# A graph layer and eight experts on one core: one index and one fetch per tile for the first expert of a loop, counts reordered, broadcasts behind its rows

## The chip, the core and the metric

The kernel runs on one core of a Trainium2 chip. Its engines are TensorE (PE in the profile: matmuls and transposes), VectorE (DVE), ScalarE (ACT), GpSimd (POOL, which issues the indexed transfers) and SyncE (SP, which issues all others); 16 DMA engines move the data. The metric is the time on the device in microseconds. The kernel before takes 855.9 us, the median of 3 runs from 855.1 to 855.96.

## The reference

Two residual blocks act on x, 1354 rows of 512 values in float32.

```python
x = x + (adj @ (layernorm(x) @ gnn_w) + gnn_bias)      # adj is 1354 x 1354
x = x + ffn(layernorm(x))

def ffn(z):                                            # 2 loops over the same weights
    for _ in range(2):
        zn = rmsnorm(z, norm_w)
        combine = combine_weights(zn)                  # [tokens, 8]
        h = silu(einsum('td,efd->tef', zn, w1))        # 8 experts, 512 -> 1024
        y = einsum('tef,edf->ted', h, w2)              # 1024 -> 512
        z = z + einsum('ted,te->td', y, combine)
    return z
```

`combine_weights` takes 4 macro logits and 4 x 2 micro logits for each token, keeps the best 2 of 4 groups, and of each the better one of 2 experts. So a token uses 2 of 8 experts, and all other entries of combine are zero.

## The kernel before

The 1354 tokens are padded to 11 tiles of 128. Products in float32 are made from a high and a low part of each operand (float32r), three matmuls for one. First comes the graph layer, then for each loop L in (0, 1) the routing, and then the experts e = 0 to 7, numbered k = 8 L + e over both loops.

An expert works on the tokens that chose it, three tiles of 128 slots (M = 3); what exceeds 384 tokens is done in an overflow loop. Which token stands in a slot is found by counting. `route_a` (L890) makes from the logits of a group of tiles a mask of chosen experts. The 11 tiles form four groups, of 3, 3, 3 and 2 tiles (NQ = 4). `running` (L699) has TensorE multiply the mask with a triangle of ones: L706 gives running counts of expert 0 alone, the same number on all partitions, in a bank of its own for each group; L714 gives running counts of all eight experts, always in the same bank, xt_ps[:, 1], so it waits until VectorE has taken those of the group before (semaphore `counts_taken`). On VectorE `take_e0` (L922) counts for each slot how many running counts of expert 0 are at most the slot's number, one instruction (L929) for each of the three tiles of slots; after the last group that number is the token's index. `found` (L914) turns it into the index `idx` (one instruction for all three tiles) and the limited index `idx_out`. `take_counts` (L936) adds the carry to the counts of all experts and puts them into CT. SyncE stores CT to DRAM (L384), loads the totals (L386) and broadcasts the counts of experts 1, 0 and 2 to all 128 partitions (L389); from these, later experts are searched by `find` (L1094). The count of expert 1 is searched between the blocks of expert 0.

GpSimd waits for `idx` and fetches the rows of z, 513 values each (the last is the reciprocal root), with one indexed transfer for each tile (`gather`, L424, called in L448). VectorE scales a fetched tile (L1076), TensorE turns it (`turn_x`, L760), ScalarE takes the high part and VectorE the low one (`x_lo`), and the first matmul of the expert (L798) waits for all three tiles. `turn_x` of tile 2 uses the bank of tile 0 and so waits for its low part.

The order on each engine is the order in which the code is written. In the first loop the routing of a group stands between the graph layer's tiles. In the second loop TensorE does nothing else: L773 goes over the tiles, `turn_z` of tile i, `logits` of tile i - 1, and `running` of a group where L780 says. Before that loop's fetches GpSimd also waits until the 11 columns of reciprocal roots (L382) have been stored.

Of the kernel before, what the change touches and what calls it, by code (L numbers as in the profile page):

```python
# [22 lines left out]
def adj_ffn_program(nc, N, x, adj_t, gnn_w, gnn_b, norm_w, w_route, w1, w2, out):  # L23
# [21 lines left out]
    with ExitStack() as ctx:  # L45
# [176 lines left out]
        s_e0 = sem("counts_of_first_expert")  # L222
        s_cum = sem("counts_of_all_experts")
        s_ct = sem("counts_taken")
        s_idx = sem("tokens_found")
        s_exi = sem("exponents_ready")
        s_exo = sem("exponentials_made")
# [68 lines left out]
        def _(sp):  # L296
# [75 lines left out]
            for L in range(LOOPS):  # L372
                if L > 0:
                    sp.wait_ge(s_zadd, 16 * M * E)
                    for i in range(n_tiles):
                        sp.dma_start(z_in[:, i * D:(i + 1) * D], zg[L][i * P:(i + 1) * P, 0:D]
                                     ).then_inc(s_zin[i], 16)
                    for q, tiles in enumerate(groups):
                        sp.wait_ge(s_rr, q + 1)
                        for i in tiles:  # L380
                            n = n_tiles * L + i
                            sp.dma_start(zg[L][i * P:(i + 1) * P, D:D + 1], rrms[:, n:n + 1]).then_inc(s_rst, 16)  # L382
                sp.wait_ge(s_ct, NQ * (L + 1))
                sp.dma_start(ct[L], CT[:]).then_inc(s_ctst, 16)  # L384
                sp.wait_ge(s_ctst, 16 * (L + 1))
                sp.dma_start(total[:], ct[L][:, TOK - 1:TOK].rearrange("e o -> o e")).then_inc(s_tot, 16)  # L386

                def load_counts(e):
                    sp.dma_start(cb[:, e % 3, :], ct[L][e].partition_broadcast(P)).then_inc(s_cb[e % 3], 16)  # L389

                for e in (1, 0, 2):
                    load_counts(e)
                if L == 0:
                    store_sum(n_tiles - 1)
                sp.wait_ge(s_wts, L + 1)
                sp.dma_start(wt[L][0:TOK, :].rearrange("(i p) e -> p i e", p=P), wts[:]).then_inc(s_wst, 16)
                for e in range(E):
                    k = E * L + e
                    if k + 1 < E * LOOPS:
                        for c in range(CH):  # L400
                            sp.wait_ge(s_w2l, CH * k + c + 1)
                            load_w2(k + 1, c)
                    if 1 <= e and e + 2 < E:
                        sp.wait_ge(s_yt, M * (k - 1) + 1)
                        load_counts(e + 2)
                    if k + 2 < E * LOOPS:
                        for c in range(CH):
                            sp.wait_ge(s_w1l, CH * (k + 1) + c + 1)
                            load_w1(k + 2, c)
# [12 lines left out]
        def _(pool):  # L422
# [15 lines left out]
            for L in range(LOOPS):  # L438
# [4 lines left out]
                    pool.wait_ge(s_padz, 16 * (2 * PADS + 3))  # L443
                else:
                    pool.wait_ge(s_rst, 16 * n_tiles)
                pool.wait_ge(s_idx, first + 1)
                for t in range(M):
                    gather(xin[:, t, :], zg[L], token(first, t), s_xin[t])  # L448
                pool.wait_ge(s_wst, 16 * (L + 1))
                for t in range(M):  # L450
# [209 lines left out]
        def _(pe):  # L660
# [38 lines left out]
            def running(L, q):  # L699

                tiles = groups[q]
                nt = len(tiles)
                pe.wait_ge(s_mask, NQ * L + q + 1)
                for t, i in enumerate(tiles):
                    n = rows_of(i)
                    m = pe.matmul(e0_counts(q)[:, t * P:nt * P], mask[0:n, i, 0:1].broadcast_to([n, P]),  # L706
                                  upto[0:n, 0:(nt - t) * P], start=(t == 0), stop=(t == nt - 1),
                                  skip_group_check=True)
                m.then_inc(s_e0, 1)
                if NQ * L + q > 0:  # L710
                    pe.wait_ge(s_ct, NQ * L + q)
                for t, i in enumerate(tiles):
                    n = rows_of(i)
                    m = pe.matmul(xt_ps[0:E, 1, t * P:nt * P], mask[0:n, i, :], upto[0:n, 0:(nt - t) * P],  # L714
                                  start=(t == 0), stop=(t == nt - 1), skip_group_check=True)
                m.then_inc(s_cum, 1)
# [22 lines left out]
            for i in range(n_tiles):  # L739
                pe.wait_ge(s_adjl, i + 1)  # L740
                if i >= 2:
                    pe.wait_ge(s_x1, i - 1)

                def between():
                    if i >= 1:
                        turn_z(i - 1)
                    for q, tiles in enumerate(groups):
                        if i == tiles[-1] + 2:
                            running(0, q)

                product(y_ps[:, i % 2, :],
                        [([adj[i % 2][h][:, j * P:(j + 1) * P] for h in range(2)],
                          [sup[h][:, j * D:(j + 1) * D] for h in range(2)]) for j in range(n_tiles)], s_conv, between)
                if i >= 1:
                    logits(i - 1)
            turn_z(n_tiles - 1)
            logits(n_tiles - 1)
            running(0, NQ - 1)

            def turn_x(k, t):  # L760
                pe.wait_ge(s_sc, M * k + t + 1)
# [7 lines left out]
            for L in range(LOOPS):  # L769
                first = E * L  # L770
                if L > 0:
                    pe.wait_ge(s_yt, M * first)
                    for i in range(n_tiles + 1):  # L773
# [3 lines left out]
                        if i >= 1:  # L777
                            logits(n - 1)
                        for q, tiles in enumerate(groups):
                            if i == min(tiles[-1] + 4, n_tiles) and q < NQ - 1:  # L780
                                running(L, q)
                    running(L, NQ - 1)
                for t in range(M):
                    turn_x(first, t)
                for e in range(E):
# [67 lines left out]
        def _(dve):  # L853
# [36 lines left out]
            def route_a(L, q):  # L890
# [20 lines left out]
                    scalar=2.0, in1=pick[:, t_, :, :].rearrange("p t g k -> p (t g) k"),  # L911
                    op0=ALU.is_lt, op1=ALU.mult).then_inc(s_mask, 1)

            def found(k, counts):  # L914

                step(dve.scalar_tensor_tensor(out=spill[:], in0=counts, scalar=float(TOK),
# [5 lines left out]
            def take_e0(L, q):  # L922
# [5 lines left out]
                for t in range(M):  # L928
                    ins = dve.tensor_scalar(junk[:, t, 0:n], src, mine[:, t:t + 1],  # L929
                                            0.0 if q == 0 else cnt[:, q - 1, t:t + 1], ALU.is_le, ALU.add,  # L930
                                            accum_out=cnt[:, q, t:t + 1])
                if q + 1 < NQ:
                    ins = dve.tensor_tensor(left[:, q + 1, :], mine, bc(src[:, n - 1:n], [P, M]), ALU.subtract)
                step(ins)

            def take_counts(L, q):  # L936
                n = len(groups[q]) * P
# [176 lines left out]
            for L in range(LOOPS):  # L1114
                first = E * L
                if L > 0:
                    for c in range(CH):
                        w2_lo(first, c)
                    for q in range(NQ):
                        tiles = groups[q]  # L1120
                        if q >= 2:
                            take_e0(L, q - 2)
                            take_counts(L, q - 2)
                        route_a(L, q)
                        n = n_tiles * L + tiles[0]
                        dve.wait_ge(s_rms, n + len(tiles))
                        dve.reciprocal(rrms[:, n:n + len(tiles)], rms[:, n:n + len(tiles)]).then_inc(s_rr, 1)
                    take_e0(L, NQ - 2)
                    take_counts(L, NQ - 2)
                else:  # L1130
                    route_a(L, NQ - 1)
                take_e0(L, NQ - 1)
                found(first, cnt[:, NQ - 1, :])
                take_counts(L, NQ - 1)
                exponents(L)
                if L == 0:
# [102 lines left out]
```

## Time and profile before

| | before |
|---|---|
| median of 3 runs | 855.9 us |
| the profiled execution | 857.25 us |
| its span | 855.4 us |
| TensorE matmul busy | 768.0 us, 90% |
| VectorE busy | 527.1 us, 62% |
| ScalarE busy | 341.9 us, 40% |
| GpSimd busy | 243.2 us, 28% |
| mean DMA rate | 158 GB/s |
| chain that ended last | PE 76%, DVE 12%, issue 4%, DMA 3% |
| the fetched rows in that chain (xin<-z_rows,idx) | 2% |

The busy times say how full an engine is over the whole span. The chain is followed back from the last instruction, at each step to what released it; only time in it can move the end. TensorE's granted clock was 0.50 of full speed (the lower level) from 161 to 185.5 us and from 471 to 527 us; these stretches hold the routing's end in the first loop and the routing in the second.

### The profile page before, as it was taken

The page shows a single profiled execution, that of the slowest core. Times are in us where ns is not written, and L with a number is a line of the kernel's source. Part 1 is how long each engine was busy: PE and PEld are TensorE (multiplying, and loading weights), DVE is VectorE, ACT ScalarE, POOL GpSimd, SP SyncE. Part 2 cuts the span into 40 slices and gives each one's busy share as a digit, 9 for nine tenths or more (in the row PEclk, how much of TensorE's full clock was granted, in tenths as well). Part 3 has the DMA queues.
Part 4 walks back from the last instruction along what each step waited for, and adds up shares of the span by engine and source line. Part 5 has one row for each costly group of instructions (what it writes and reads, how often), then busy time and mean ns, then how long its engine had stood idle before and what let it go on. Part 6 is the DMA issues. An engine that isn't in the chain of part 4 may idle for free.

```text
span 855.4 us, 10784 instructions
## 1 busy us (share of the span) xinstructions
PE 768.0 (90%) x3851; PEld 679.6 (79%) x3851; DVE 527.1 (62%) x956; ACT 341.9 (40%) x602; POOL 243.2 (28%) x177
## 2 busy tenths in 40 slices
PE   5999999369999999999995957999993999999995
PEld 4778788268989989889894946798993989889894
DVE  6846875558668677686653254776864147686641
ACT  4424433424445436444362432444541225444350
POOL 0000000105374463644625010515433012432502
PEclk9999999669999999999998556999996599999998
DMA  7755465617887977879758311856672045666213
GB/s 240 148 192 197 173 212 181 220 58 241 187 184 214 211 204 178 191 237 194 174 149 172 125 32 57 250 142 161 194 185 88 2 122 146 182 207 168 52 26 37
DMA packets 56669, 135.51 MB, mean 158 GB/s; under 512 B 13888, under 2 KB 13888, under 8 KB 56592
## 3 DMA queue, kind: packets, MB, share of 16 engines
q1 hardware_dynamic: 40592, 102.27, 35.3%
q0 software_dynamic: 16000, 32.23, 22.7%
q8 instruction: 46, 0.75, 0.4%
q14 instruction: 31, 0.25, 0.1%
HBM read 104.13 MB, written 30.35 MB: 157 GB/s over the span
## 4 chain that ended last, share of the span: by engine, by line
PE 76%; DVE 12%; issue 4%; DMA 3%; ACT 2%; DVEq 1%; POOL 1%; POOLq 0%; ACTq 0%
PE h_ps L798 10%; PE h_ps L800 10%; PE h_ps L799 10%; PE y_ps L843 8%; PE y_ps L841 8%; PE y_ps L842 8%; PE xt_ps L663 4%; DVE W L863 4%; PE y_ps L668 4%; PE y_ps L670 4%; PE y_ps L669 4%; PE h_ps L695 2%; DMA xin<-z_rows,idx 2%; DVE hT L863 1%; DVE xin L1076 1%
## 5 line engine op out<-in xcount | busy, mean ns | idle before, releaser
L798 PE MATMUL h_ps<-area,W 128*128 128x384 f32 x512 | 173.5, 339 | 2.9 <-issue 2.9
L799 PE MATMUL h_ps<-area,W 128*128 128x384 f32 x512 | 173.2, 338 | 0.0
L800 PE MATMUL h_ps<-area,W 128*128 128x384 f32 x512 | 173.0, 338 | 0.0
L863 DVE TENSOR_TENSOR W<-raw,W 128x1024 fp32r<-128x1024 f32 (+1 forms) x132 | 156.9, 1203 | 19.2 <-ACT W L499 19.2
L499 ACT CAST W<-raw 128x1024 fp32r<-128x1024 f32 (+1 forms) x132 | 130.1, 1035 | 80.9 <-PE y_ps L843 78.9
L424 POOL DMA_INDIRECT xin<-z_rows,idx x48 | 61.1, 1274 | 338.0 <-DVE idx L918 328.0
L841 PE MATMUL y_ps<-W,hT 128*128 128x512 f32 x384 | 152.0, 396 | 2.0 <-issue 2.0
L843 PE MATMUL y_ps<-W,hT 128*128 128x512 f32 x384 | 150.2, 391 | 0.0
L842 PE MATMUL y_ps<-W,hT 128*128 128x512 f32 x384 | 149.8, 390 | 0.0
L428 POOL DMA_INDIRECT out<-y_out,idx_out x48 | 78.1, 1628 | 131.2 <-DMA out<-y_out,idx_out 80.7
L563 ACT ACTIVATE tmp<-h_ps 128x384 f32<-128x384 f32 x128 | 63.0, 492 | 120.8 <-PE h_ps L800 120.2
L863 DVE TENSOR_TENSOR hT<-tmp,hT 128x384 fp32r<-128x384 f32 x128 | 71.2, 557 | 59.4 <-ACT hT L564 59.2
L798 PEld LDWEIGHTS h_ps<-area,W 128*128 128x128 f32 x512 | 97.7, 191 | 4.2 <-issue 3.6
L799 PEld LDWEIGHTS h_ps<-area,W 128*128 128x128 f32 x512 | 97.7, 191 | 0.5
L800 PEld LDWEIGHTS h_ps<-area,W 128*128 128x128 f32 x512 | 97.7, 191 | 0.0
L1111 DVE TENSOR_SCALAR y_out<-y_ps,wsel 128x512 f32<-128x512 f32 x48 | 35.9, 748 | 95.9 <-PE y_ps L843 95.8
L842 PEld LDWEIGHTS y_ps<-W,hT 128*128 128x128 f32 x384 | 72.2, 188 | 16.3 <-issue 2.2
L843 PEld LDWEIGHTS y_ps<-W,hT 128*128 128x128 f32 x384 | 72.1, 188 | 15.4
L841 PEld LDWEIGHTS y_ps<-W,hT 128*128 128x128 f32 x384 | 72.2, 188 | 13.8
L499 ACT CAST area<-xt_ps 128x512 fp32r<-128x512 f32 x49 | 27.4, 588 | 134.7 <-PE xt_ps L663 134.7
L424 POOL DMA_INDIRECT wsel<-combine,idx x48 | 57.2, 1191 | 66.5 <-DMA combine<-wts 52.5
L1097 DVE TENSOR_SCALAR_CACHE_REDUCE junk<-cb,slot_f 128x1408 f16<-128x1408 f16 x42 | 70.3, 1673 | 0.0
(163 smaller groups left out, 984.9 us busy)
## 6 DMA issues: line engine op xcount, KB each, us to landing
raw<-w SPq DMA_DIRECT2D x128, 512.0 KB, 5.3
raw<-adj_t SPq DMA_DIRECT2D x11, 704.0 KB, 4.3
z_rows<-zbuf SPq DMA_DIRECT2D x22, 256.5 KB, 3.5
cb<-counts SPq DMA_DIRECT2D x16, 352.0 KB, 5.7
raw<-x SPq DMA_DIRECT2D x11, 256.0 KB, 3.1
half<-x SPq DMA_DIRECT2D x11, 256.0 KB, 2.6
out<-half SPq DMA_DIRECT2D x11, 256.0 KB, 3.9
hT<-z_rows SPq DMA_DIRECT2D x11, 256.0 KB, 5.8
```

The lines of the kernel that those rows point to most:

```text
L424: pool.indirect_dma_start(dst, None, rows, bass.IndirectOffsetOnAxis(ap=index, axis=0)).then_inc(ready, 16)
L428: pool.indirect_dma_start(rows, bass.IndirectOffsetOnAxis(ap=index, axis=0), src, None, compute_op=ALU.add).then_inc(ready, 16)
L499: act.copy(dst, src).then_inc(ready, 1)
L563: act.activation(tmp[:, fb % 2, :], h_ps[:, fb % 3, 0:MT], ACT.Silu)
L798: pe.matmul(dst, w1_part(0, kd, fb), xT[0][:, kd, :], start=(kd == 0), stop=False)
L799: pe.matmul(dst, w1_part(0, kd, fb), xT[1][:, kd, :], start=False, stop=False)
L800: mm = pe.matmul(dst, w1_part(1, kd, fb), xT[0][:, kd, :], start=False, stop=(kd == KD - 1))
L841: pe.matmul(dst, ah, w2_part(0, kf), start=(kf == 0), stop=False)
L842: pe.matmul(dst, ah, w2_part(1, kf), start=False, stop=False)
L843: mm = pe.matmul(dst, al, w2_part(0, kf), start=False, stop=(kf == KF - 1))
L863: dve.tensor_tensor(dst, src, hi.bitcast(F32), ALU.subtract).then_inc(ready, 1)
L1097: ins = dve.tensor_scalar(junk[:, t, :], cb[:, k % E % 3, :], slot_f[:, t:t + 1], 0.0, ALU.is_le, ALU.add, accum_out=cnt[:, 0, t:t + 1])
```

## The change

For expert 0 of each loop `take_e0` of the last group makes an index for each tile as soon as that tile's count is done (`found_e0`), and GpSimd fetches tile by tile on a new semaphore. SyncE waits for all three fetched tiles before it issues the broadcasts. `running` is split: `running_all` does the counts of all experts. In the second loop `running` of the groups stands earlier, the third group's expert-0 counts ahead of the last logits, and its counts of all experts behind the fourth group's expert-0 counts; VectorE takes counts in an order that follows.

```diff
@@ SyncE
+                for t in range(M):
+                    sp.wait_ge(s_xin[t], 16 * (E * L + 1))
                 for e in (1, 0, 2):
                     load_counts(e)
@@ GpSimd
-                pool.wait_ge(s_idx, first + 1)
                 for t in range(M):
+                    pool.wait_ge(s_idx0, M * L + t + 1)
                     gather(xin[:, t, :], zg[L], token(first, t), s_xin[t])
@@ TensorE, running
                 m.then_inc(s_e0, 1)
+
+            def running_all(L, q):
+                tiles = groups[q]
+                nt = len(tiles)
                 if NQ * L + q > 0:
                     pe.wait_ge(s_ct, NQ * L + q)
@@ TensorE, first loop
                         if i == tiles[-1] + 2:
                             running(0, q)
+                            running_all(0, q)
...
             running(0, NQ - 1)
+            running_all(0, NQ - 1)
@@ TensorE, second loop
                         for q, tiles in enumerate(groups):
-                            if i == min(tiles[-1] + 4, n_tiles) and q < NQ - 1:
+                            if i == tiles[-1] + (2 if q == NQ - 2 else 3):
                                 running(L, q)
+                                if q < NQ - 2:
+                                    running_all(L, q)
                     running(L, NQ - 1)
+                    running_all(L, NQ - 2)
+                    running_all(L, NQ - 1)
@@ VectorE
+            def found_e0(k, t):
+
+                step(dve.scalar_tensor_tensor(out=spill[:, t:t + 1], in0=cnt[:, NQ - 1, t:t + 1], scalar=float(TOK),
+                                              in1=slot_f[:, t:t + 1], op0=ALU.is_ge, op1=ALU.mult))
+                dve.tensor_tensor(idx[:, k % 3, t:t + 1], cnt[:, NQ - 1, t:t + 1], spill[:, t:t + 1], ALU.add
+                                  ).then_inc(s_idx0, 1)
@@ VectorE, take_e0
+                    if q + 1 == NQ:
+                        step(ins)
+                        found_e0(E * L, t)
                 if q + 1 < NQ:
                     ins = dve.tensor_tensor(left[:, q + 1, :], mine, bc(src[:, n - 1:n], [P, M]), ALU.subtract)
-                step(ins)
+                    step(ins)
+                else:
+                    dve.wait_ge(s_idx0, M * (L + 1))
+                    dve.tensor_scalar(idx_out[:, E * L % 3, :], idx[:, E * L % 3, :], pad_row[:, 0:1], None, ALU.min
+                                      ).then_inc(s_idx, 1)
@@ VectorE, second loop
                         tiles = groups[q]
+                        if q >= 1:
+                            take_e0(L, q - 1)
                         if q >= 2:
-                            take_e0(L, q - 2)
                             take_counts(L, q - 2)
                         route_a(L, q)
...
-                    take_e0(L, NQ - 2)
-                    take_counts(L, NQ - 2)
                 else:
                     route_a(L, NQ - 1)
                 take_e0(L, NQ - 1)
-                found(first, cnt[:, NQ - 1, :])
+                if L > 0:
+                    take_counts(L, NQ - 2)
                 take_counts(L, NQ - 1)
                 exponents(L)
```

TensorE in the second loop, before, from the logits of tile 7 on. L663 turns a tile, L695 are logits, L706 are expert 0's counts, L714 the counts of all experts; z_loaded9 marks the turn of tile 9.

```order
L695 MATMUL h_ps<-wrn,zT 128x12 [waits zT_copied]
L695 MATMUL h_ps<-wrn,zT 128x12 x3
L663 MATMUL y_ps<-ident,hT 128x128 [waits zT_copied,z_loaded9]
L663 MATMUL y_ps<-ident,hT 128x128 x3
L695 MATMUL h_ps<-wrn,zT 128x12 [waits zT_copied]
L695 MATMUL h_ps<-wrn,zT 128x12 x3
L706 MATMUL h_ps<-upto,mask 128x384 [waits mask_made]
L706 MATMUL h_ps<-upto,mask 128x256
L706 MATMUL h_ps<-upto,mask 128x128
L714 MATMUL xt_ps<-upto,mask 8x384 [waits counts_taken]
```

The same place in the changed kernel, again from the logits of tile 7 on. L666, L698, L709 and L721 are the lines that were L663, L695, L706 and L714.

```order
L698 MATMUL h_ps<-wrn,zT 128x12 [waits zT_copied]
L698 MATMUL h_ps<-wrn,zT 128x12 x3
L709 MATMUL h_ps<-upto,mask 128x384 [waits mask_made]
L709 MATMUL h_ps<-upto,mask 128x256
L709 MATMUL h_ps<-upto,mask 128x128
L721 MATMUL xt_ps<-upto,mask 8x384 [waits counts_taken]
L721 MATMUL xt_ps<-upto,mask 8x256
L721 MATMUL xt_ps<-upto,mask 8x128
L666 MATMUL y_ps<-ident,hT 128x128 [waits zT_copied,z_loaded9]
L666 MATMUL y_ps<-ident,hT 128x128 x3
L698 MATMUL h_ps<-wrn,zT 128x12 [waits zT_copied]
```

The second group's counts of both kinds have moved ahead of the turn of tile 9 and the logits of tile 8.

VectorE at the end of the second loop's routing, before: from the last mask (L908) to the last index (L918). L929 are the counts by slot, L943 takes the counts of all experts.

```order
L908 SCALAR_TENSOR_TENSOR mask<-rank,pick 128x16 [waits vector_steps]
L1127 RECIPROCAL rrms<-rms 128x2 [waits rms_made]
L929 TENSOR_SCALAR junk,cnt<-h_ps,left,cnt 128x384 [waits counts_of_first_expert]
L929 TENSOR_SCALAR junk,cnt<-h_ps,left,cnt 128x384 x2
L933 TENSOR_TENSOR left<-left,h_ps 128x3
L943 TENSOR_SCALAR CT<-xt_ps,carry 8x384 [waits counts_of_all_experts,vector_steps]
L944 TENSOR_TENSOR carry<-xt_ps,carry 8x1
L929 TENSOR_SCALAR junk,cnt<-lg_ps,left,cnt 128x256 [waits vector_steps,counts_of_first_expert]
L929 TENSOR_SCALAR junk,cnt<-lg_ps,left,cnt 128x256 x2
L916 SCALAR_TENSOR_TENSOR spill<-cnt,slot_f 128x3 [waits vector_steps]
L918 TENSOR_TENSOR idx<-cnt,spill 128x3 [waits vector_steps]
```

The same place in the changed kernel, where L921 makes the mask, L949 counts by slot, L931 makes an index and L970 takes counts of all experts.

```order
L921 SCALAR_TENSOR_TENSOR mask<-rank,pick 128x16 [waits vector_steps]
L1155 RECIPROCAL rrms<-rms 128x2 [waits rms_made]
L949 TENSOR_SCALAR junk,cnt<-lg_ps,left,cnt 128x256 [waits counts_of_first_expert]
L929 SCALAR_TENSOR_TENSOR spill<-cnt,slot_f 128x1 [waits vector_steps]
L931 TENSOR_TENSOR idx<-cnt,spill 128x1 [waits vector_steps]
...
L960 TENSOR_SCALAR idx_out<-idx,pad_row 128x3 [waits tokens_of_first_expert_found]
L970 TENSOR_SCALAR CT<-xt_ps,carry 8x384 [waits counts_of_all_experts]
L971 TENSOR_TENSOR carry<-xt_ps,carry 8x1
L970 TENSOR_SCALAR CT<-xt_ps,carry 8x256 [waits vector_steps,counts_of_all_experts]
```

The third group's counts by slot now stand ahead of this piece, before the last logits are copied, and both takings of counts of all experts stand behind the last index.

## Rows read from the trace of the kernel before

**Rows 1.** Chain that ended last, whole span, both seams: start us, us, what.

```profile
167.44 8.51 DMA xin<-z_rows,idx
...
511.09 7.08 DMA xin<-z_rows,idx
```

**Rows 2.** Timeline, first loop's seam: start us, us, engine, line, operation, [idle before <-releaser].

```profile
159.86 0.18 DVE L896 COPY lg<-lg_ps 128x24 f32<-128x24 f32 x1 [1.59 <-PE lg_ps L695]
...
161.81 0.54 DVE L929 TENSOR_SCALAR_CACHE_REDUCE junk<-lg_ps,left,cnt 128x256 f16<-128x256 f32 x1 [0.60 <-PE lg_ps L706]
...
163.53 0.16 DVE L918 TENSOR_TENSOR idx<-cnt,spill 128x3 uint32<-128x3 f32 x1
...
164.61 1.24 POOL L424 DMA_INDIRECT xin<-z_rows,idx  x1 [163.23 <-DVE idx L918]
...
166.91 1.39 SPq L389 DMA_DIRECT2D cb<-counts  x3
...
175.97 0.75 DVE L1076 SCALAR_TENSOR_TENSOR xin<-xin,w_norm 128x512 f32<-128x512 f32 x1 [3.45 <-DMA xin<-z_rows,idx]
...
180.01 0.66 PE L798 MATMUL h_ps<-area,W 128*128 128x384 f32 x1 [1.45 <-issue]
```

**Rows 3.** Line L424, three fetches one by one: issue ns and start, landing us.

```profile
L424 POOL DMA_INDIRECT xin<-z_rows,idx x1: 954/954/954, 167.4 to 167.4; - x1
...
DMA to landing us min/median/max: 8.5/8.5/8.5
...
L424 POOL DMA_INDIRECT xin<-z_rows,idx x1: 1019/1019/1019, 508.5 to 508.5; - x1
...
DMA to landing us min/median/max: 3.4/3.4/3.4
...
L424 POOL DMA_INDIRECT xin<-z_rows,idx x1: 948/948/948, 544.1 to 544.1; - x1
...
DMA to landing us min/median/max: 4.0/4.0/4.0
```

**Rows 4.** Chain that ended last, second loop's routing around tile 8.

```profile
493.48 0.94 PE y_ps L663 x4
494.43 1.51 PE h_ps L695 x8
495.94 0.65 PE h_ps L706 x3
496.58 0.73 PE xt_ps L714 x3
```

**Rows 5.** Timeline, end of the second loop's routing.

```profile
501.62 0.18 DVE L896 COPY lg<-lg_ps 128x24 f32<-128x24 f32 x1 [1.55 <-PE lg_ps L695]
...
502.97 0.66 DVE L929 TENSOR_SCALAR_CACHE_REDUCE junk<-h_ps,left,cnt 128x384 f16<-128x384 f32 x1
...
505.72 0.48 PE L714 MATMUL xt_ps<-upto,mask 128*8 128x256 bf16 x2 [2.19 <-DVEq L945]
...
507.48 0.16 DVE L918 TENSOR_TENSOR idx<-cnt,spill 128x3 uint32<-128x3 f32 x1
...
508.48 1.02 POOL L424 DMA_INDIRECT xin<-z_rows,idx  x1 [41.35 <-DVE idx L918]
508.50 0.31 DVE L949 TENSOR_TENSOR lg<-lg,rrms 128x132 f32<-128x132 f32 x1
...
518.19 0.75 DVE L1076 SCALAR_TENSOR_TENSOR xin<-xin,w_norm 128x512 f32<-128x512 f32 x1 [2.92 <-DMA xin<-z_rows,idx]
```

**Rows 6.** Page, part 6, two kinds of store: count, KB each, landing us.

```profile
z_rows<-zbuf SPq DMA_DIRECT2D x22, 256.5 KB, 3.5
...
z_rows<-rrms SPq DMA_DIRECT2D x11, 0.5 KB, 1.5
```

**Rows 7.** Timeline, the search for expert 1 in the second loop.

```profile
534.78 1.67 DVE L1097 TENSOR_SCALAR_CACHE_REDUCE junk<-cb,slot_f 128x1408 f16<-128x1408 f16 x1
```

**Rows 8.** Timeline of GpSimd, a fetch of a later expert.

```profile
306.92 1.83 POOL L424 DMA_INDIRECT xin<-z_rows,idx  x1 [0.31 <-issue]
```

More of the change, by code:

```diff
@@ L224, in adj_ffn_program @@
         s_ct = sem("counts_taken")
+        s_idx0 = sem("tokens_of_first_expert_found")
         s_idx = sem("tokens_found")
```

## The prediction

> **What bounds the kernel now.** The page's shares of the chain come first: TensorE carries 76% of it, so most of the run is matmuls that this change leaves alone. The chain of waits in order of time then shows where it is not TensorE. At the start of each of the two loops one piece is by far the longest: the third fetch of rows for expert 0, 8.51 us in the first loop and 7.08 in the second [rows 1]. The timeline of the first seam [rows 2] says what surrounds it: expert 0's counts start on VectorE at 161.81, all three index columns come from one instruction at 163.53, GpSimd issues the first fetch at 164.61 and the third at 167.44, and SyncE issues three broadcasts of counts (352 KB each) from 166.91, before the third fetch. The rows are scaled at 175.97 and the first matmul of the expert starts at 180.01. So each seam ends on the third fetch, and 4.04 us follow it (scaling, turning, splitting, first wait). The second loop ends in the same instructions behind its scaling at 518.19 [rows 5], and I take the same 4.04 for them.
>
> The landings say why the third is late [rows 3]. With the broadcasts beside it, the third fetch took 8.5 us from issue to landing. The first fetch of the second loop, ahead of the broadcasts, took 3.4. Of three back-to-back fetches of the same size for a later expert, in a stretch with no broadcast, the third took 4.0.
>
> **The change, first loop.** Each tile now gets its own last count, spill and index, and its own fetch.
> The first count starts at 161.81. A count with its accumulator takes 0.55, and spill and index about 0.20 each by the distance to the index row, so the first index is finished near 162.76, not at 163.69: 0.93 earlier. GpSimd started 0.92 after the index began to be usable (163.69 to 164.61), hence now at 163.68. It also waits for the last rows of z to be stored; their stores are issued 158.3 to 158.7 and such a store takes 3.5 (median) [rows 6], so they are there by about 162.2, or, with a slow one, near 163. I take 163.8. The third fetch came 2.83 behind the first (164.61 to 167.44), and the other two indices are ready every 0.91 us, faster than fetches are issued, so it goes out at 166.6.
> Landing: bounds 3.4 (a fetch alone) and 4.5 (half a microsecond above the 4.0 row, for an unlucky neighbour); the far bound is that nothing improves, 8.5, which is a rival below. I take 3.7 to 3.8, between the two quiet rows. The rows are then scaled at 170.4 instead of 175.97: **5.6 earlier**, of which 0.8 is the earlier index and 4.8 the absence of the broadcasts. Bounds 4.7 and 6.0.
> What could be late next there: VectorE issues nine small instructions where there were three, so expert counts, exponents and the last sum slip by 0.94. The first scaling then could start near 167.5, as the first fetch lands at 167.4; ScalarE's table load and the first turn end within 0.1 us of each other near 169.4. Neither reaches 170.4. The matmul starts 4.04 later, at 174.4.
>
> **The broadcasts.** SyncE holds them until all three fetches have landed, about 170.4, so they land by about 179 if they take the 8.5 of the slowest transfer in [rows 3]. Behind them in its queue stand one store of the sum and the store of the weights of tokens, which waits for VectorE until far into expert 0. The counts of expert 1 are first read by the search at 534.78 in the second loop [rows 7], which is released by expert 0's own blocks: 12.5 us behind a matmul at 522.2. With broadcasts issued about 516.4 and that search near 533 there are over 16 us for them, so this wait costs nothing; if it had no cover, each microsecond of landing beyond 16 would stand in the sum. The totals for the table are loaded ahead of it.
>
> **The change, second loop.** Here the order of TensorE's work also changes, and this is the part that costs. Each tile of z is a turn and its logits, 0.94 + 1.51 us, with TensorE in the chain throughout [rows 4]. Counts of the second group (0.65 for expert 0, 0.73 for all experts) stood behind the logits of tile 8; now they stand ahead of them: +1.38 for these logits. Worse, the counts for all experts share one bank, so the second group's may only be written when VectorE has taken the first group's. VectorE now takes those after expert 0's counts of the second group, which TensorE has only just made. In the old trace the same sequence is there for the third group: counts start at 502.97, are followed by taking CT, and TensorE is released at 505.72 (2.75 us, and its row says that it sat idle for VectorE) [rows 5]. So TensorE stands about 2.8 to 2.9 us, in the middle of the logits. Queued behind it are the logits of tiles 8 to 10. Logits of tile 8 end at 495.94 + 4.3 = 500.2.
> Then one tile (2.45) and the third group's expert-0 counts (0.65): 503.3 to 503.4. VectorE takes these and the second group's counts of all experts, 2.75 us, and at 506.15 starts on the last group, instead of 501.62. But nothing of another group is now behind it: from copying the logits to the first count were 1.95 us in the first loop (159.86 to 161.81), so 508.1; first index 0.95 later, 509.05; GpSimd 0.9 later, **509.95 instead of 508.48, 1.5 late**. Storing the root column to the rows takes 1.5 [rows 6] and starts when VectorE has it, 507.6, on SyncE with two issues: 509.5, just ahead of GpSimd.
> Third fetch: 2.6 behind the first (508.48 to 511.09), 512.55, lands at 516.35 instead of 518.19: **1.8 earlier**, bounds 1.0 (4.5) and 2.2 (3.4).
> Is VectorE itself late there? Its third index is done near 510.9, then two takings of counts with TensorE's in between (about 2.1), then exponents (five instructions, the first 0.31, about 1.0 in all): 514.2. First scaling from 514.2, turn, split, and the third turn near 517.5, equal to what the third fetch gives. So below 3.4 us of landing nothing more is won here; above, the fetch decides.
>
> **Sum.** 5.6 + 1.8 = 7.4 us. After the first matmul of an expert everything (VectorE's counts, token weights, loads of weights) is released by that expert's own work, so the gain is carried. The profiled execution took 857.25 (span 855.4 and 1.85 around it), which becomes 849.85. It was 1.35 above the median of 855.9; for the median the forecast is **848.5**. The granted clock is 0.50 in both seams and rises some 5 us into expert 0; with shorter gaps it could rise one microsecond sooner or later, which at half speed is about 0.5 us each.
>
> By the Trainium skill, page "DMA: Bandwidth & Descriptors", section "Anatomy of one DMA — SWDGE (gpsimd) path", a transfer of this kind costs about 2.0 us and its bytes at 436 GB/s: 2.6 for 128 rows of 2052 bytes. Estimated by that page, a fetch would land 3.55 after issue, and the sum would be 7.8 in place of 7.4.
> Issuing can be slower too: while VectorE subtracts two tiles in SBUF, one fetch took 1.83 to issue [rows 8] against 0.95 to 1.24 in the seams. If the now later exponents did this to the last fetch in both loops, it would cost 2 x 0.9, which the range takes in. The skill's page "SBUF — State Buffer", section "Who interferes with whom", has a VectorE instruction with two inputs in SBUF keep GpSimd from reading there until it has ended. Estimated by that page, with the 0.31 of the first exponent instruction [rows 5] as the whole wait in each loop, the sum would be 6.8; the 1.83 row agrees that such neighbours slow an issue.
>
> **Rivals.**
> A. The second loop gives nothing: TensorE's standing time and the broken-up tail of VectorE take 3 to 4 us, not 1.5, or the fetch waits for the root column. For it: the slack at 509.5 and at 514.2 is small. Against it: each duration is from the same instructions. Then only 5.6 minus up to 1.5 is left: 850.3 to 851.8.
> B. The fetches are late by themselves (three queued behind each other), not by the broadcasts. For it: in both loops second and third were slower in turn. Against it: 4.0 for a third one in a quiet stretch. Then the first loop wins 0.8 and the second loses 1.5: 856.6, no measurable change.
> C. Slower: the same as B, but with TensorE's wait behind the second group costing more than one taking of counts. Its place is the count matmul of all experts behind tile 7. Every microsecond there is a microsecond for the second seam. If the third landings stay at 8.5 and 7.1, it decides from 3.9 us of standing instead of 2.9; at 5 us the time is 855.9 + 0.7 + 2.1 = 858.7. With landings at 3.8 it would need over 10 us, which no wait of VectorE in this stretch suggests.
> D. The held broadcasts delay expert 1's search. It needs them to land over 16 us after issue; the slowest transfer of [rows 3] took 8.5. Then up to all is given back: 854 to 856.
>
> **How the numbers follow.** Forecast case 0.74 (its own range 846.5 to 850.3), A 0.13, B 0.07, C 0.03, D 0.03. The range to hold 8 in 10 reaches from 846.0 (both bounds at their best, an earlier clock) over A to 852.0. A measurement of this kernel tells 0.2%, 1.7 us, from no change. Faster by more than that: forecast, A and some of D, 0.89. Within: B and part of D, 0.07. Slower: C and what I have not seen, 0.04.
>
> **What would show it.** First loop: the third fetch issued near 166.6, landing in 3.4 to 4.0, and the matmul at 174.4. Broadcasts issued near 170.5 and no wait at expert 1's search. Second loop: TensorE idle for about 2.9 us before the second group's counts of all experts; the first fetch at about 510, later than now; the third landing in 3.4 to 4.0; first matmul some 1.8 earlier relative to the loop's start. I am wrong if the third landing stays over 6 us, if TensorE's idle there is over 4 us, or if expert 0 gives the gain back.

## The result, and the profile after

The changed kernel takes 851.84 us (median of 6 runs, 849.04 to 852.48), the kernel before 855.57 beside it: ratio 0.9951, 95% interval 0.9935 to 0.9967. Two more measurements of the same program, each beside its own runs of the kernel before, gave 0.9927 (0.9911 to 0.9943) and 0.9943 (0.9924 to 0.9963). So the gain is 3.7 to 6.0 us by the difference of medians. The profiled execution took 851.79 with a span of 850.0, against 857.25 and 855.4.

The chain of waits of the changed kernel (start us, us, what), its two third fetches, against [rows 1]:

```profile
167.91 3.86 DMA xin<-z_rows,idx
...
509.59 3.63 DMA xin<-z_rows,idx
```

8.51 and 7.08 us have become 3.86 and 3.63. The timeline of the changed kernel, both seams (start us, us, engine, line, operation, idle before and who ended it), answers [rows 2] and [rows 5]:

```profile
161.37 0.18 DVE L909 COPY lg<-lg_ps 128x24 f32<-128x24 f32 x1 [1.59 <-PE lg_ps L698]
...
165.18 1.14 POOL L427 DMA_INDIRECT xin<-z_rows,idx  x1 [163.81 <-DVE idx L931]
...
167.91 1.32 POOL L427 DMA_INDIRECT xin<-z_rows,idx  x1 [0.30 <-issue]
...
171.80 0.75 DVE L1103 SCALAR_TENSOR_TENSOR xin<-xin,w_norm 128x512 f32<-128x512 f32 x1 [0.76 <-DMA xin<-z_rows,idx]
171.86 1.30 SPq L390 DMA_DIRECT2D cb<-counts  x3
...
175.83 0.66 PE L811 MATMUL h_ps<-area,W 128*128 128x384 f32 x1 [1.45 <-issue]
...
467.67 1.09 PE L666 MATMUL xt_ps<-ident,hT 128*128 128x128 f32 x4 [11.82 <-issue]
...
493.44 0.80 PE L721 MATMUL xt_ps<-upto,mask 128*8 128x384 bf16 x3 [2.81 <-DVEq L972]
...
502.75 0.18 DVE L909 COPY lg<-lg_ps 128x24 f32<-128x24 f32 x1
...
504.21 0.80 SPq L383 DMA_DIRECT2D z_rows<-rrms  x2
...
505.48 0.16 DVE L931 TENSOR_TENSOR idx<-cnt,spill 128x1 uint32<-128x1 f32 x1
...
506.97 1.02 POOL L427 DMA_INDIRECT xin<-z_rows,idx  x1 [43.90 <-DVE idx L931]
...
513.24 0.75 DVE L1103 SCALAR_TENSOR_TENSOR xin<-xin,w_norm 128x512 f32<-128x512 f32 x1 [0.67 <-DMA xin<-z_rows,idx]
...
517.28 0.66 PE L811 MATMUL h_ps<-area,W 128*128 128x384 f32 x1 [1.45 <-issue]
```

The two ends of the second loop's seam in the kernel before:

```profile
471.18 1.09 PE L663 MATMUL xt_ps<-ident,hT 128*128 128x128 f32 x4 [11.28 <-issue]
...
522.23 0.66 PE L798 MATMUL h_ps<-area,W 128*128 128x384 f32 x1 [1.45 <-issue]
```

Absolute times don't compare here, since the two executions differ ahead of the change: the first loop's last logits are copied at 161.37, and at 159.86 before. So I measure each seam from its own start. Seam 1 runs from that copy to the first matmul of expert 0: 175.83 - 161.37 = 14.46 us, before 20.15. Seam 2 runs from the first turn of the second loop to the first matmul of expert 0 there: 517.28 - 467.67 = 49.61, before 522.23 - 471.18 = 51.05. Together 7.1 us less. Around them the changed execution was 1.5 slower at its start, 0.7 slower between the seams and 0.4 faster behind them, which leaves the 5.4 between the two spans.

Seam 2 also has a loss in it: TensorE's idle time of 2.81 before the second group's counts of all experts (L721). No such idle time stands there in the kernel before.

### The profile page after: what moved, and what is told of

It is laid out like the page before. It is cut to its first block, busy times and chain, and to the rows that moved or that the text cites. A ratio compares the mean times of both kernels' runs of the same rounds, so it can differ in the third digit from the quotient of the medians.

```text
span 850.0 us, 10794 instructions
## 1 busy us (share of the span) xinstructions
PE 768.0 (90%) x3851; PEld 679.7 (80%) x3851; DVE 528.5 (62%) x964; ACT 342.4 (40%) x602; POOL 246.8 (29%) x177
## 4 chain that ended last, share of the span: by engine, by line
PE 77%; DVE 12%; issue 4%; DMA 2%; ACT 2%; POOL 1%; DVEq 1%; ACTq 0%; POOLq 0%; SPq 0%
PE h_ps L811 10%; PE h_ps L813 10%; PE h_ps L812 10%; PE y_ps L854 8%; PE y_ps L856 8%; PE y_ps L855 8%; PE xt_ps L666 5%; DVE W L876 4%; PE y_ps L671 4%; PE y_ps L673 4%; PE y_ps L672 4%; PE h_ps L698 2%; DVE hT L876 1%; DVE xin L1103 1%; DMA xin<-z_rows,idx 1%
```

## The experiments

All times are medians; each ratio is to runs of the kernel before on the same chip in the same group (856.77, 856.74 and 856.44 us for the three groups of experiments, 855.57 beside the first profile of the changed kernel). Seams are in microseconds, read from one profile of each kernel.

| kernel | median us | ratio, 95% interval | seam 1 | seam 2 |
|---|---|---|---|---|
| before, first profile | 855.57 | | 20.15 | 51.05 |
| before_again | 857.47 | 1.001, 0.9995 to 1.0025 | 20.27 | 50.47 |
| changed, first profile | 851.84 | 0.9951, 0.9935 to 0.9967 | 14.46 | 49.61 |
| after_again | 850.71 | 0.9927, 0.9911 to 0.9943 | 14.52 | 49.80 |
| after_third | 850.88 | 0.9943, 0.9924 to 0.9963 | 14.42 | 49.82 |
| order_only | 856.17 | 0.9983, 0.9967 to 0.9999 | 19.59 | 50.53 |
| hold_only | 850.44 | 0.9929, 0.9906 to 0.9952 | 15.38 | 47.68 |
| hold_first | 855.11 | 0.998, 0.9966 to 0.9995 | 19.16 | 50.93 |
| one_early | 852.63 | 0.9953, 0.9935 to 0.9971 | 16.61 | 48.91 |
| tiles_only | 848.79 | 0.9901, 0.9882 to 0.9921 | 14.38 | 48.58 |
| no_hold | 851.96 | 0.9948, 0.993 to 0.9967 | 14.40 | 49.79 |
| hold_tiles | 847.98 | 0.9895, 0.9877 to 0.9913 | 15.03 | 47.59 |
| no_stand | 847.92 | 0.9894, 0.9877 to 0.9911 | 14.80 | 46.53 |
| no_stand_no_hold | 848.16 | 0.99, 0.988 to 0.992 | 14.53 | 47.63 |

In seam 2 of tiles_only and of no_stand_no_hold 1.7 and 1.1 us are waits of TensorE for a tile of z to be loaded; of the others only order_only has one, of 0.2.

**How much a kernel moves by itself.** before_again is the kernel before with nothing changed.

> The kernel before, unchanged, to see how far its own runs and its own profile move. Theory T (the change gives what the two seams show, 5.7 and 1.4 us, and the start of the program and the start of the second loop vary by 0.5 to 1.5 us from run to run): 855.6 and a ratio of 1.000, and a second profile whose first loop's last logits are copied 0.5 to 1.5 us away from the 159.86 of the first profile. Rival R (the changed kernel loses 1.5 us at its start for a reason of its own): the second profile copies them at 159.9 again.

The ratio is 1.001. The copy stood at 158.59, 1.3 ahead of the first profile, with the seams the same within 0.6. So the start moves by over a microsecond from run to run, and rival R's exact repeat at 159.9 did not come. (The two profiles of before are still the first and the fourth earliest of 14, which I come back to below.)

**The hold alone.** To the kernel before:

```diff
+                for t in range(M):
+                    sp.wait_ge(s_xin[t], 16 * (E * L + 1))
                 for e in (1, 0, 2):
```

> Before, with the broadcasts held until the first expert's three fetches have landed, nothing else. Theory T (the third fetch is late because of the broadcasts): third landing 3.6 to 4.0 in both loops instead of 8.5 and 7.1, so 4.6 and 3.3 us less, 847.7, which beats the changed kernel. Rival B (three fetches queued behind each other are late by themselves): landings stay, 855.6. Rival D (held broadcasts delay something later): landings improve, but expert 0 takes longer, 850 to 855.

Theory T holds for the fetches: the third ones landed 3.8 and 3.7 us after issue, and seams 1 and 2 became 4.8 and 3.1 shorter than the mean of the two profiles of the kernel before. Rival B falls. The time fell by 6.3, less than the 7.9 of the seams, and lies 2.7 above the 847.7 that I named.

**Index and fetch per tile alone.** The changed kernel without the hold and with the old order of both engines in the second loop (the edit is the reverse of those hunks).

> Index and fetch per tile only: no hold, order of the second loop as before. Theory T: the first fetch is issued 0.9 earlier and the broadcasts 0.9 later, so the third fetch meets them 1.8 us later: issued at 166.5 of the old time, broadcasts at 167.8; it lands 4.5 to 6 after issue in both loops, and 3 to 5 us are won in the first and 2 to 4 in the second: 848 to 851. Rival B: 0.9 in each loop, 853.8.

It gained 8.0, the upper end. The mechanism missed: I expected the third fetch to be slowed less, to 4.5 to 6, and it landed after 3.8 and 3.7, as if alone, though nothing held the broadcasts. From the timeline of tiles_only in the first seam:

```profile
168.53 1.32 POOL L425 DMA_INDIRECT xin<-z_rows,idx  x1 [0.30 <-issue]
...
170.13 1.39 SPq L390 DMA_DIRECT2D cb<-counts  x3
...
172.33 0.75 DVE L1099 SCALAR_TENSOR_TENSOR xin<-xin,w_norm 128x512 f32<-128x512 f32 x1 [0.77 <-DMA xin<-z_rows,idx]
```

The fetches go out earlier and VectorE takes the counts later, so the broadcasts fall 1.60 us behind the third fetch by themselves, and they no longer touch it.

**The new order alone.** `running` split and moved, VectorE's order with it; one index for all tiles, no hold.

> The new order of the second loop's counts only, one index for all tiles, no hold. Theory T: TensorE stands 2.8 us behind the second group's counts, the first fetch is issued 2.8 later relative to the loop's start (1.5 to 2.0 with the index per tile, and 0.9 more without); counts of all experts are stored 1.2 later relative to that fetch, so the third fetch is slowed less, 1 to 2 us: 856.5 to 857.5. Rival O (the order helps): under 855.

The mechanism came as expected and its price was hidden. In seam 2 of order_only:

```profile
497.41 0.80 PE L718 MATMUL xt_ps<-upto,mask 128*8 128x384 bf16 x3 [2.82 <-DVEq L955]
...
511.38 1.02 POOL L424 DMA_INDIRECT xin<-z_rows,idx  x1 [44.06 <-DVE idx L928]
...
513.99 0.94 POOL L424 DMA_INDIRECT xin<-z_rows,idx  x1 [0.30 <-issue]
...
515.53 1.39 SPq L389 DMA_DIRECT2D cb<-counts  x3
```

TensorE stands (sits idle) for 2.82, and the first fetch is issued 40.02 us after the first turn (471.36) instead of 37.30, 2.7 late. But the counts are stored later still: the broadcasts are 1.54 behind the third fetch, which landed after 3.8, where the two profiles of the kernel before have 7.1 and 6.5. That gave back the 2.7. The time is 856.17, ratio just below 1, and not the 856.5 to 857.5 that I expected.

**The hold taken out of the changed kernel.**

```diff
-                for t in range(M):
-                    sp.wait_ge(s_xin[t], 16 * (E * L + 1))
                 for e in (1, 0, 2):
```

> The changed kernel without the wait that holds the broadcasts. Theory T: in the first loop they go out near 169.7 instead of 171.9, 1.8 behind the third fetch's issue at 167.9, which then lands after 5 to 6.5 instead of 3.9; in the second they go out at 512.5 anyhow, 0.7 before the fetch lands, at most 0.3 us lost. 853 to 854.5. Rival B: 851.8.

Here I was wrong on the mechanism: with the broadcasts 1.52 behind (167.75 against 166.23) the fetch landed in 3.8, not in 5 to 6.5, and both seams are those of the changed kernel, 14.40 and 49.79. The time, 851.96 where I expected 853 to 854.5, is 1.3 above after_again in the same group, and the intervals of the ratios overlap. By the seams the hold is worth nothing beside an index per tile. Beside tiles_only, which differs from no_hold in the second loop's order alone, it also shows what that order costs: 848.79 (ratio 0.9901) against 851.96 (0.9948), with intervals that don't overlap.

**Where the price begins.** To the kernel before, a hold for the first fetch only, which puts the broadcasts between the two cases above.

```diff
+                sp.wait_ge(s_xin[0], 16 * (E * L + 1))
                 for e in (1, 0, 2):
```

> Before, with the broadcasts held only until the first of the three fetches has landed: they go out 0.8 to 1.1 behind the third fetch's issue (before: 0.4 to 0.6 ahead of it; without the hold in the changed kernel 1.5 behind, where it lands in 3.8). Theory T (a fetch is slowed only while its own descriptors are still to be written or just behind): landing 3.8 to 4.5, the seams as with the full hold, 15.4 and 47.7, about 850. Rival S (any overlap of transfers slows): landing 6 to 7, seams 2 to 3 us longer than with the full hold each, 854.

Rival S had the numbers, theory T did not. The row of the third fetch in seam 1 by itself:

```profile
L425 POOL DMA_INDIRECT xin<-z_rows,idx x1: 953/953/953, 168.0 to 168.0; - x1
...
DMA to landing us min/median/max: 7.5/7.5/7.5
```

The broadcasts went out at 168.69, 0.73 behind the issue at 167.96, and still the fetch took 7.5; in seam 2, 0.81 behind, it was scaled 7.0 after issue. The second fetch, 2.0 ahead of them, took 3.4. The cause that rival S gave, any overlap, doesn't hold: the third fetches of tiles_only and no_hold were also under way when the broadcasts went out, 1.5 to 1.6 behind, and were not slowed. For a third fetch 0.8 behind costs nearly as much as 0.5 ahead.

**How much of it.** One of three broadcasts as before, two held.

```diff
-                for e in (1, 0, 2):
+                load_counts(1)
+                for t in range(M):
+                    sp.wait_ge(s_xin[t], 16 * (E * L + 1))
+                for e in (0, 2):
                     load_counts(e)
```

> Before, with one of the three broadcasts (352 KB) issued as before, 0.5 ahead of the third fetch, and the other two held until the fetches have landed. Theory T (bytes ahead in the engines' queues decide): the third landing 4.5 to 5.5, about 1.2 us above 3.7 (352 KB at 300 GB/s), so 3.5 us of the first seam's 4.8 and 2.2 of the second's 3.3 are won: about 851. Rival S2 (one broadcast ahead is as bad as three): 8 and 6.5 to 7, 856.

As theory T said. The timeline of one_early, seam 1:

```profile
166.27 0.96 POOL L427 DMA_INDIRECT xin<-z_rows,idx  x1 [0.30 <-issue]
...
171.26 0.75 DVE L1079 SCALAR_TENSOR_TENSOR xin<-xin,w_norm 128x512 f32<-128x512 f32 x1 [0.34 <-DMA xin<-z_rows,idx]
```

The third was scaled 5.0 after issue. With none it is 3.7 to 4.0, with three 8.5: 1.2 us for the first broadcast, 3.5 for the other two with the store of 256 KB that follows them in this loop. In seam 2, which has no such store, it is 4.9 with one broadcast and 7.1 and 6.5 with three. The time with its 852.63 lies 1.6 above what I named.

**The hold with the old order.** The changed kernel with the second loop's order as before.

> Hold and index per tile, the second loop's order of counts as before. Theory T: the first loop as in the changed kernel, in the second TensorE doesn't stand and the first fetch is issued 2.9 us sooner after the loop's start than in the changed kernel (0.9 sooner than before), so 2.9 less than the changed kernel, 848.9. Rival O (the new order helps, the loss in the second loop is the fetch's): 851.8 or more.

847.98, 2.7 less than after_again in the same group, and seam 2 is 2.2 shorter; the first fetch is issued 36.36 after the first turn, 2.9 sooner than in the changed kernel, as theory T said. The order of the second loop is a loss. Seam 1 is 0.6 longer than in the changed kernel: its first fetch had to wait for a store of z's rows and went out 4.53 after the copy, not 3.81. In this profile second and third fetches of seam 2 landed only after 5.2 and 4.5 us, though the broadcasts (510.39) were issued only when they had landed; only the store of counts (22 KB) and the totals were beside them. That is unexplained; with 3.7 the seam would be near 47.

**The order mended.** The changed kernel, with the second group's counts of all experts one tile later on TensorE, and VectorE taking them ahead of the third group's counts of expert 0.

```diff
                         for q, tiles in enumerate(groups):
+                            if q == NQ - 3 and i == tiles[-1] + 4:
+                                running_all(L, q)
                             if i == tiles[-1] + (2 if q == NQ - 2 else 3):
                                 running(L, q)
-                                if q < NQ - 2:
+                                if q < NQ - 3:
                                     running_all(L, q)
@@ VectorE
+                        if q == NQ - 1:
+                            take_counts(L, q - 2)
                         if q >= 1:
                             take_e0(L, q - 1)
-                        if q >= 2:
+                        if 2 <= q < NQ - 1:
                             take_counts(L, q - 2)
```

> The changed kernel with one difference in the second loop: the second group's counts of all experts stand one tile later (behind the logits of tile 8, where VectorE has taken the first group's), and VectorE takes them ahead of expert 0's counts of the third group. Theory T: TensorE's idle of 2.8 falls to under 0.3, VectorE is free when the last logits come, and the first fetch is issued 4.2 us sooner than in the changed kernel relative to the loop's start; the exponents then end near the third landing, so 3.5 to 4.2 less: 847.6 to 848.3. Rival O: 851.8.

847.92 and seam 2 at 46.53, 3.3 below the changed kernel's. From the timeline of no_stand:

```profile
492.25 0.80 PE L721 MATMUL xt_ps<-upto,mask 128*8 128x384 bf16 x3 [0.45 <-DVEq L974]
...
498.28 0.18 DVE L911 COPY lg<-lg_ps 128x24 f32<-128x24 f32 x1
...
502.51 1.02 POOL L427 DMA_INDIRECT xin<-z_rows,idx  x1 [40.06 <-DVE idx L933]
```

TensorE's idle time is 0.45. The first fetch is 36.02 behind the first turn (466.49), 3.3 sooner than in the changed kernel and not 4.2. VectorE was not free when the last logits came: their copy at 498.28 has no idle time before it, it follows the third group's counts of expert 0. Against the old order, though, nothing is shown to be won: the time is that of hold_tiles (847.98), and most of the 1.1 between their second seams is the late fetch of hold_tiles.

**The same without the hold.** The hold's lines taken out of no_stand.

> The kernel with TensorE not standing, without the hold. Theory T: with an index per tile the broadcasts come 1.5 behind the third fetch anyway, so the hold is worth nothing: the seams 14.4 to 14.8 and 46.5, the time as with the hold within 0.5, 847.9. Rival: the hold still protects the second loop, 849.

848.16, seam 1 at 14.53: the same time, and the third fetch of seam 1 landed after 3.9 with the broadcasts 1.71 behind its issue. In seam 2 the wait for a tile of z stands in the way of a comparison from the first turn; from the copy of the last logits to the matmul it is 14.69, and 14.74 with the hold.

**The changed kernel again, twice.**

> The changed kernel again, beside the kernels of this group. Theory T: 851.8, the third landings 3.6 to 3.9, TensorE idle 2.8 before the second group's counts of all experts. If its last logits of the first loop are copied at 161.4 again, that later start belongs to the kernel; if at 159.9, to the run.

> The changed kernel a third time, with its profile, to settle the size of the gain: the ratios so far are 0.9951 and 0.9927. Theory V (the two seams give 6.8 us in every run, the rest of the program varies by up to 3 us from run to run): seams 14.5 and 49.7 again, ratio 0.990 to 0.995, the copy of the first loop's last logits anywhere between 158.6 and 162. Rival: seams differ from those by over 0.5.

Seam 1 was 14.46, 14.52 and 14.42, seam 2 49.61, 49.80 and 49.82. The copy stood at 161.37, 160.11 and 160.51. So the later start is not fixed to the program; the seams repeat to about 0.2.

## Why the prediction was right, and where it was not

**Direction and range.** Faster, and 851.84 lies between 846.0 and 852.0, but at its upper end. The forecast was 7.4 us less; the three measurements of the changed kernel gave 3.7, 6.0 and 5.6. The forecast case by itself stood for a gain of 5.6 to 9.4 (846.5 to 850.3): two of the three are at its lower end, and the one that goes with 851.84 is outside it. That this median fell into the range is owed to the room left for rival A, whose mechanism did not come, since the second seam still gave 1.0. That part is luck.

**First seam.** Expected 5.6, measured 5.74 as the mean of three profiles against two (20.21 to 14.47). The first fetch went out 3.81 after the copy of the logits (165.18 - 161.37) instead of 4.75, 0.94 earlier, as computed (0.93, of which the sum took 0.8). The landing was 3.8 to 3.9 in the three profiles, at the upper edge of the 3.7 to 3.8 that I took. The third fetch was also slow to issue, 1.32 against 0.95, beside an addition of two tiles in SBUF on VectorE; counted from its start it landed no later for that than 3.9. 4.04 us from the scaling to the matmul (4.03) held.

**What the 4.8 was owed to.** Here the working named the wrong part of the change. I put the absence of the broadcasts down to the hold, as if without it they would still run into the third fetch. tiles_only and no_hold show that the slip of both ends suffices. In no_hold the third fetch goes out 6.55 after the copy instead of 7.58 and the broadcasts 8.07 instead of 7.05, so their distance goes from -0.53 to +1.52. The prediction had both slips (index 0.93 earlier, counts 0.94 later) and didn't put them together.

**The broadcasts' wait costs nothing.** Held: in the first loop expert 1's search starts 14.13 after the first matmul in the changed kernel (189.96) and in the kernel before (194.14), in the second 12.49 and 12.55 after it. From the matmul to the second loop's first turn it was 290.99 to 291.84 in the changed kernel and 291.06 and 291.17 before. Rival D is out.

**Second seam.** Expected 1.8, measured 1.0 (50.76 to 49.74 as means). TensorE's standing was right: 2.81 for the 2.8 to 2.9 named, and the copy of the last logits comes 35.08 after the first turn, 34.97 by my sum. Two terms were mis-sized. The first fetch was 2.0 late and not 1.5: the first index ends at 505.64, and GpSimd starts 1.33 later instead of the 0.84 of the kernel before. The root columns' stores are issued up to 504.64 and such a store took 1.5 to land, so 506.1, and 0.84 after that is 506.97, exactly where GpSimd began. That is the clause of rival A on the root column; it cost 0.5. The same distance stands in no_stand (4.23 from copy to first fetch, 4.22 in the changed kernel), so this wait is in both and is no part of the difference between them. No run took the wait away by itself, so it is the reading that fits and not a test. The other term is the kernel before: its third fetch took 7.1 in the profile that I had, and 6.5 in the second one, so part of what I took from it was one profile's luck.

**What the order was worth.** I priced it at a delay of 1.5 us inside a term that was still a gain. hold_tiles and no_stand show what that hides: with everything else of the change kept, leaving the order alone takes 2.2 off seam 2 (near 3 without that profile's late fetches), and mending it 3.2. A reader of my sum would have kept the order. By itself it ends as no loss (order_only) only because a delay of the counts' store happens to move the broadcasts off the third fetch.

**From the seams to the time.** The seams give 6.8 us; the time gave 3.7, 6.0 and 5.6. The step "the gain is carried" is right for what stands between and behind the seams within a microsecond. What is ahead of seam 1 is the same code in all kernels, and the copy of the last logits came between 158.59 and 161.98 in the 14 profiles. Over all kernels the medians follow the seams to 1 or 2 us, the first measurement of the changed kernel (3.7) apart: hold_tiles 8.4 by the seams and 8.8 in time, tiles_only 8.0 and 8.0, hold_only 7.9 and 6.3, the changed kernel 6.8 and about 5.1, no_hold 6.8 and 4.8. Part of the start is already there at the first matmul of the program (11.64 to 12.98, when inputs are loaded side by side). Whether the changed kernels start later on average by something of their own, as the two early profiles of before would allow, stays open; 14 single profiles with a spread of 3 us don't tell.

**The clock.** The prediction left open that TensorE's clock could rise sooner with shorter gaps. In the first loop the granted clock stayed at 0.50 until about 180.6, 4.7 us behind the matmul at 175.83, where before it was 5.5 behind; in the second loop it was 4.6 and 4.7. At half speed 0.8 us sooner is worth 0.4, which can't be told from the scatter of the stretch behind.

**Rivals B and C.** B is out: with no broadcast within 1.5 us the third fetch took 3.6 to 4.0 in all but one seam. C needed TensorE to stand over 3.9 with the third landings still late, and over 10 with landings at 3.8; it stood 2.8.

## What to carry to other kernels

When a short transfer that the chain waits for and a long one that nobody waits for are issued within a microsecond of each other, measure from the trace which is issued first and by how much: here 0.8 us (0.73 or 1.52 behind) decided 3.7 us, and moving the two apart by two microseconds did as much as an explicit wait, where moving them by 1.3 won only 1 us of the first seam. When one change has parts, price each part against the version without that part, not against the old kernel, since a part that loses can ride on one that wins. And before moving a group of work forward on one engine, follow its single-buffered result to the engine that empties it: that engine will empty it after whatever the same move made it do first.

## What the runs showed of the hardware

Landing of the third fetch (262 KB in 128 rows) after issue, by the time from its issue to that of three broadcasts of 352 KB on SyncE's queue:

| broadcasts issued | landing us | from |
|---|---|---|
| 0.57 to 0.29 ahead | 6.5 to 8.6 | before, before_again, order_only seam 1 |
| 0.73 and 0.81 behind | 7.5 and 7.0 | hold_first |
| 1.52 to 1.71 behind | 3.7 to 3.9 | order_only seam 2, tiles_only, no_hold seam 1, no_stand_no_hold seam 1 |
| over 3 behind | 3.6 to 4.5 | the kernels with the hold, seam 2 of no_hold and no_stand_no_hold |
| one broadcast only, 0.59 and 0.38 ahead | 5.0 and 4.9 | one_early |

The step for the third fetch lies between 0.8 and 1.5 us behind the issue. The second fetches of the same profiles fall in between and show no step. Alone a second fetch took 3.4 to 3.8 (5.2 in the unexplained seam of hold_tiles):

| broadcasts issued, behind the second fetch | landing us | from |
|---|---|---|
| 0.72 | 6.2 | before_again seam 1 |
| 0.76 | 5.6 | before seam 1 |
| 0.88 | 5.0 | before_again seam 2 |
| 0.91 | 4.7 | before seam 2 |
| 0.99 | 4.6 | order_only seam 1 |
| one broadcast only, 0.69 and 0.91 | 5.2 and 4.7 | one_early |

So the price falls with the distance, and at the same distance a second fetch paid less (5.6 at 0.76) than a third (7.5 at 0.73). That the fetch is safe once GpSimd's own instruction for it is over (0.95 to 0.98) doesn't fit either: at 0.99 it still took 4.6. What orders the two stays open. The Trainium skill, page "DMA: Bandwidth & Descriptors", section "Queues, rings and completion order", says that each DMA engine goes round its queues and switches at packet ends. By that a fetch beside a broadcast would get about every second packet, and an estimate by the 436 GB/s of that page's section "Anatomy of one DMA — SWDGE (gpsimd) path" is 0.6 us more than alone, 4.3. With three broadcasts ahead of a third fetch or up to 0.8 behind it 6.5 to 8.6 were measured, so equal turns don't account for it here.
